# Comparison lanes in PSUM, scatter sums copied out once per set of 40 tiles, and 51 dense blocks beside 1520 gathered tiles

### What is the reference?

```python
h = relu(layernorm(x))
xs, xd = h[src], h[dst]
att = sigmoid(xs @ W_att[:d] + xd @ W_att[d:] + b_att)
messages = (xs @ W_msg + b_msg) * att
aggregated = segment_sum(messages, dst, num_segments=num_nodes)
gi = aggregated @ W_ih.T + b_ih;  gh = h @ W_hh.T + b_hh     # split into r, z, n
r = sigmoid(i_r + h_r);  z = sigmoid(i_z + h_z);  n = tanh(i_n + r * h_n)
h_new = (1 - z) * n + z * h
out = x + gamma * (h_new - mean(h_new)) * rsqrt(var(h_new) + eps) + beta
```

### What was edited?

One block of 128 nodes moves from the dense part to the gathered one: 51 blocks and 1520 tiles in place of 52 and 1480. The rows of lanes for the comparisons are copied once to a PSUM bank, and both comparisons read them there. Their place in SBUF becomes a buffer for the sums of one set. The four groups of a set are summed in four windows of one PSUM bank (before: two banks, one group in each by turns); VectorE copies the 256 columns out at once, when the set's last tile is summed, and adds the four windows to `agg` from SBUF, one in each of four steps. The first scatter of a set is put one tile later, behind that copy. The read of the windows' places into registers moves from a set's first step to the end of its last.

```diff
-BLOCKS = 52
+BLOCKS = 51
-SPARSE = 1480
+SPARSE = 1520
-GROUP_LAG = 3
+SET_LAG = 2
+ADDED_LAG = SET_LAG + GROUPS_S
...
+def scattered_at(t):
+    k, i = t // SET, t % SET
+    if k == 0 or i > 1:
+        return (t,)
+    return ((), (t - 1, t))[i]
...
-        lane_lo = sb("lane_lo", [P, P, 2], BF16)
-        lane_key = sb("lane_key", [P, KEYS], BF16)
+        lanes = sb("lanes", [P, GROUPS_S * WIN])
+        lane_lo = lanes[:, 0:P].bitcast(BF16).rearrange("p (l w) -> p l w", w=2)
+        lane_key = lanes[:, P:P + HI].bitcast(BF16)
+        set_sums = lanes[:, :].rearrange("p (g n) -> p g n", n=WIN)
...
+        def ps_window(g):
+            return ps[:, SP_BANK, (g % GROUPS_S) * WIN:(g % GROUPS_S + 1) * WIN]
+        ps_lanes = ps[:, LANE_BANK, 0:P + HI]
...
             def lo_hots(b, batch):
-                    lo_hot[:, batch % 2, :, :, :], lane_lo[:, :, :].unsqueeze(1).broadcast_to((P, BATCH // 2, P, 2)),
+                    lo_hot[:, batch % 2, :, :, :], ps_lane_lo.bitcast(BF16).rearrange("p (l w) -> p l w", w=2).unsqueeze(1).broadcast_to(
+                        (P, BATCH // 2, P, 2)),
...
             def key_hots(b, batch):
-                    lane_key[:, :].rearrange("p (h w) -> p h w", w=2).unsqueeze(1).broadcast_to((P, BATCH, HI, 2)),
+                    ps_lane_key.bitcast(BF16).rearrange("p (h w) -> p h w", w=2).unsqueeze(1).broadcast_to(
+                        (P, BATCH, HI, 2)),
...
             def add_group(g, base):
-                dve.wait_ge(tiles_summed, g * GROUP + GROUP)
+                dve.wait_ge(sums_kept, g // GROUPS_S + 1)
                 wait_reuse(dve, groups_added, g)
-                nc.vector.tensor_tensor(window, ps[:, SP_BANK + g % 2, 0:WIN], window, ALU.add).then_inc(groups_added, 1)
+                nc.vector.tensor_tensor(window, set_sums[:, g % GROUPS_S, :], window, ALU.add).then_inc(groups_added, 1)
+            def keep_set(k):
+                dve.wait_ge(tiles_summed, (k + 1) * SET)
+                wait_reuse(dve, groups_added, k * GROUPS_S)
+                nc.vector.tensor_copy(lanes[:, :], ps[:, SP_BANK, 0:GROUPS_S * WIN]).then_inc(sums_kept, 1)
...
+            dve.wait_ge(edges_kept, 11)
+            nc.vector.tensor_copy(ps_lanes, lanes[:, 0:P + HI]).then_inc(lanes_kept, 1)
...
                         if t % SET == 0:
                             set_ready(dve, t // SET)
-                            g = max(0, t // GROUP - 1)
-                            bases = dict(enumerate(group_bases(g, GROUPS_S - (t == 0), ENGINE.DVE), g))
+                        if t % SET == SET_LAG - 1 and t > SET:
+                            keep_set(t // SET - 1)
                         mask(t)
-                        if t % GROUP == GROUP_LAG and t > GROUP:
-                            add_group(t // GROUP - 1, bases[t // GROUP - 1])
+                        if t > SET and SET_LAG <= t % SET < ADDED_LAG:
+                            of = t % SET - SET_LAG
+                            add_group((t // SET - 1) * GROUPS_S + of, bases[of])
...
+                    if t is not None and t % SET == SET - 1:
+                        bases = set_bases(t // SET)
...
             def scatter(t):
                 pe.wait_ge(masks_ready, t + 1)
-                if t % GROUP == 0:
-                    wait_reuse(pe, groups_added, g - 1)
-                nc.tensor.matmul(ps[:, SP_BANK + g % 2, 0:WIN], row_ring[:, t % ROWS_RING, 0:D],
+                if t % SET == 0:
+                    wait_reuse(pe, sums_kept, t // SET)
+                nc.tensor.matmul(ps_window(g), row_ring[:, t % ROWS_RING, 0:D],
...
-                        scatter(t)
+                    for of in scattered_at(t) if t is not None else ():
+                        scatter(of)
```

More of the change, by code:

```diff
@@ L71, in groups_before @@
 def groups_before(u, s):
-    return GROUPS if u == BLOCKS and s > LAST_TILES + GROUP_LAG else max(0, tiles_before(u, s) - GROUP_LAG - 1) // GROUP
+    if u == BLOCKS and s > LAST_TILES + ADDED_LAG:
+        return GROUPS
+    return GROUPS_S * (max(0, tiles_before(u, s) - ADDED_LAG) // SET)
+def scattered_at(t):
[3 more added lines that the diff above has]
+    return ((), (t - 1, t))[i]
 def groups_needed(j):
@@ L316, in gnn_program @@
         ps = ctx.enter_context(nc.psum_tensor("ps", [P, 8, 512], F32))
-        AM_BANK, SP_BANK, GRU_BANK = 4, 5, 7
+        AM_BANK, SP_BANK, LANE_BANK, GRU_BANK = 4, 5, 6, 7
         def ps_rows(b, j):
@@ L329, in ps_quad @@
                 "p t (h w) -> p h t w", w=2)
+        def ps_window(g):
+            return ps[:, SP_BANK, (g % GROUPS_S) * WIN:(g % GROUPS_S + 1) * WIN]
+        ps_lanes = ps[:, LANE_BANK, 0:P + HI]
+        ps_lane_lo = ps[:, LANE_BANK, 0:P]
+        ps_lane_key = ps[:, LANE_BANK, P:P + HI]
         def turn_bank(e):
@@ L387, in gnn_program @@
         score_loaded = sems("score_loaded", 2)
+        lanes_kept = sem("lanes_kept")
+        sums_kept = sem("sums_kept")
         gathered = sems("gathered", ROWS_RING)
@@ L662, in _ @@
                         load_x_again(c)
-                    if u == BLOCKS and s == LAST_TILES + GROUP_LAG + 1:
+                    if u == BLOCKS and s == LAST_TILES + ADDED_LAG + 1:
                         sp.wait_ge(groups_added, GROUPS)
@@ L738, in _ @@
                            allow_small_or_imprecise_dtypes=True).then_inc(consts_made, 1)
-            nc.gpsimd.iota(lane_lo[:, :, :], [[1, P], [0, 2]], base=0, channel_multiplier=0,
+            nc.gpsimd.iota(lane_lo, [[1, P], [0, 2]], base=0, channel_multiplier=0,
                            allow_small_or_imprecise_dtypes=True).then_inc(consts_made, 1)
-            nc.gpsimd.iota(lane_key[:, :], [[1, KEYS]], base=0, channel_multiplier=0,
+            nc.gpsimd.iota(lane_key, [[1, KEYS]], base=0, channel_multiplier=0,
                            allow_small_or_imprecise_dtypes=True).then_inc(consts_made, 1)
@@ L1196, in add_group, with set_bases @@
             def add_group(g, base):
-                dve.wait_ge(tiles_summed, g * GROUP + GROUP)
+                dve.wait_ge(sums_kept, g // GROUPS_S + 1)
                 wait_reuse(dve, groups_added, g)
                 window = agg[:, bass.ds(base, WIN)]
-                nc.vector.tensor_tensor(window, ps[:, SP_BANK + g % 2, 0:WIN], window, ALU.add).then_inc(groups_added, 1)
+                nc.vector.tensor_tensor(window, set_sums[:, g % GROUPS_S, :], window, ALU.add).then_inc(groups_added, 1)
+            def set_bases(k):
+                return group_bases(k * GROUPS_S, GROUPS_S, ENGINE.DVE)
+            def keep_set(k):
+                dve.wait_ge(tiles_summed, (k + 1) * SET)
+                wait_reuse(dve, groups_added, k * GROUPS_S)
+                nc.vector.tensor_copy(lanes[:, :], ps[:, SP_BANK, 0:GROUPS_S * WIN]).then_inc(sums_kept, 1)
             def keep_pairs(b, q):
@@ L1234, in gru_new @@
                 nc.vector.bn_stats(bn_all[:, entry, :], new).then_inc(new_done, 1)
+            dve.wait_ge(edges_kept, 11)
+            nc.vector.tensor_copy(ps_lanes, lanes[:, 0:P + HI]).then_inc(lanes_kept, 1)
             keys_ready(dve, 0)
+            dve.wait_ge(lanes_kept, 1)
             lo_hots(0, 0)
             key_hots(0, 0)
-            bases = {}
+            bases = ()
             for u in range(UNITS):
@@ L1247, in _ @@
                             set_ready(dve, t // SET)
-                            g = max(0, t // GROUP - 1)
-                            bases = dict(enumerate(group_bases(g, GROUPS_S - (t == 0), ENGINE.DVE), g))
+                        if t % SET == SET_LAG - 1 and t > SET:
+                            keep_set(t // SET - 1)
                         mask(t)
-                        if t % GROUP == GROUP_LAG and t > GROUP:
-                            add_group(t // GROUP - 1, bases[t // GROUP - 1])
-                    if u == BLOCKS and s == LAST_TILES + GROUP_LAG:
-                        bases = dict(enumerate(group_bases(GROUPS - 1, 1, ENGINE.DVE), GROUPS - 1))
-                        add_group(GROUPS - 1, bases[GROUPS - 1])
+                        if t > SET and SET_LAG <= t % SET < ADDED_LAG:
+                            of = t % SET - SET_LAG
+                            add_group((t // SET - 1) * GROUPS_S + of, bases[of])
+                    if u == BLOCKS and s == LAST_TILES + SET_LAG:
+                        keep_set(SETS - 1)
+                        for of, base in enumerate(bases):
+                            add_group((SETS - 1) * GROUPS_S + of, base)
                     if s == 1 and u > 1:
@@ L1491, in _ @@
                     t = tile_at(u, s)
-                    if t is not None:
-                        scatter(t)
+                    for of in scattered_at(t) if t is not None else ():
+                        scatter(of)
                     if u < BLOCKS and s % PER_BEAT in (0, 2):
```

### What does the profiler show before the change?

One profiled execution on the slowest core, in us unless ns is written; L12 is line 12 of the kernel. 1 busy time (PEld: TensorE's weight loads), 2 busy tenths in 40 slices (PEclk: granted clock), 3 DMA queues, 4 the chain that ended last, 5 costly groups with the idle time before them and its releaser, 6 DMA issues.

```text
span 2607.2 us, 53903 instructions
## 1 busy us (share of the span) xinstructions
PE 2198.3 (84%) x18202; PEld 2073.8 (80%) x18202; DVE 2046.5 (78%) x4413; ACT 2024.4 (78%) x6980; POOL 1612.1 (62%) x1578
## 2 busy tenths in 40 slices
PE   3343899998989898989989888989998989899997
PEld 2332788888888888888888888888888888888887
DVE  3555888888888888888887888888888888887884
ACT  0229878888888888888888888888888888888853
POOL 4334666666666666666666666666666666666660
PEclk8665789999999999999999999999999999999998
DMA  5453222222222222222222222222222222222245
GB/s 143 133 166 89 49 51 52 53 54 52 53 53 54 54 53 52 53 52 54 50 55 51 53 53 55 54 54 53 53 53 54 54 52 55 52 55 51 53 130 172
DMA packets 167472, 171.57 MB, mean 66 GB/s; under 512 B 79461, under 2 KB 131735, under 8 KB 166943
## 3 DMA queue, kind: packets, MB, share of 16 engines
q0 software_dynamic: 49856, 102.96, 18.1%
q1 hardware_dynamic: 114564, 61.63, 9.4%
q10 hardware_dynamic: 2776, 3.52, 0.6%
HBM read 141.32 MB, written 26.65 MB: 64 GB/s over the span
## 4 chain that ended last, share of the span: by engine, by line
PE 55%; DVE 18%; ACT 15%; issue 8%; another core or an unknown queue 3%; DMA 1%; DVEq 0%; ACTq 0%
PE ps L1465 32%; ACT big L910 12%; PE ps L1450 9%; PE ps L1460 7%; DVE big L1209 6%; DVE gate_ring L1193 3%; ACT gate_ring L906 3%; DVE key_hot L1179 2%; PE ps L1471 2%; PE ps L1472 2%; DVE lo_hot L1172 1%; DVE big L1138 1%; PE ps L1473 1%; PE ps L1474 1%
## 5 line engine op out<-in xcount | busy, mean ns | idle before, releaser
L782 POOL DMA_INDIRECT row_ring<-node_table,set_idx x1480 | 1530.1, 1034 | 847.3 <-PE ps L1450 468.4
L910 ACT ACTIVATE big<-set_score,big 128x128 f32<-128x128 f32 x5096 | 1634.6, 389 | 343.1 <-PE ps L1465 295.7
L1465 PE MATMUL ps<-big 128*128 128x128 f32 x10192 | 1468.0, 283 | 8.2 <-issue 7.5
L1465 PEld LDWEIGHTS ps<-big 128*128 128x128 f32 x10192 | 1283.0, 195 | 13.7 <-issue 11.9
L1209 DVE TENSOR_TENSOR big<-ps,big 128x784 f32<-128x784 f32 x832 | 804.9, 967 | 28.3 <-remote 13.8
L1450 PE MATMUL ps<-gate_ring,row_ring 128*128 128x64 f32 x2960 | 569.3, 275 | 208.0 <-DVE gate_ring L1193 104.8
L1450 PEld LDWEIGHTS ps<-gate_ring,row_ring 128*128 128x128 f32 x2960 | 460.0, 196 | 302.1 <-DVE gate_ring L1193 158.0
L1193 DVE SCALAR_TENSOR_TENSOR gate_ring<-lane,set_rel,gate_ring 128x64 f32<-128x64 f32 x1480 | 417.4, 282 | 354.5 <-ACT gate_ring L906 231.9
L906 ACT ACTIVATE gate_ring<-set_win,row_ring 128x64 f32<-128x64 f32 x1480 | 485.0, 335 | 23.5 <-DMA row_ring<-node_table,set_idx 19.6
L1460 PE MATMUL ps<-key_hot,lo_hot 128*128 128x196 bf16 x3328 | 431.2, 252 | 30.6 <-issue 10.1
L1179 DVE TENSOR_TENSOR key_hot<-lane_key,set_key 128x1568 bf16<-128x1568 bf16 x416 | 403.3, 970 | 0.0
(11 more groups left out here) (129 smaller groups left out, 972.5 us busy)
## 6 DMA issues: line engine op xcount, KB each, us to landing
row_ring<-node_table,set_idx POOLq DMA_INDIRECT x1480
big<-in_x_dram SPq DMA_DIRECT2D x48, 256.0 KB
h_blk<-hT_spill SPq DMA_DIRECT2D x97, 64.0 KB
node_table<-big SPq DMA_DIRECT2D x24, 258.0 KB
hT_spill<-big SPq DMA_DIRECT2D x24, 256.0 KB
out_dram<-big SPq DMA_DIRECT2D x24, 256.0 KB
set_win<-dst_scores SPq DMA_DIRECT2D x148, 32.0 KB
set_score<-dst_scores SPq DMA_DIRECT2D x52, 64.0 KB
```

Of the source, the lines that this page charges most:

```text
L782: nc.gpsimd.indirect_dma_start(row_ring[:, t % ROWS_RING, :], None, table, bass.IndirectOffsetOnAxis(ap=set_idx[:, t // SET % 2, t % SET:t ...
L910: return nc.scalar.activation(a_buf[b % 2][:, h, :], set_score[:, b % 2, :], ACT.Sigmoid, bias=m_all[:, h, D:ROW])
L1465: return nc.tensor.matmul(ps[:, AM_BANK, 0:P], m_all[:, h, 0:D], a_buf[b % 2][:, h, :], start=h == 0, stop=h == HI - 1)
```

### How long did it take before?

| | |
|---|---|
| time, median of 3 runs (lowest, highest) | 2600.74 us (2598.59, 2604.77) |
| the profiled execution: its time, its span | 2608.96 us, 2607.2 us |
| busy, share of the span: PE, DVE, ACT, POOL | 84%, 78%, 78%, 62% |
| busy from 1500 to 2000 us: PE, ACT, DVE, POOL | 451.10, 426.18, 412.48, 330.94 us of 500 |
| the chain that ended last, by engine | PE 55%, DVE 18%, ACT 15%, issue 8% |
| PE L1460 (`build`), busy, x3328 | 431.2 us |
| POOL L782, the gathers, x1480 | median 944 ns |

### What was predicted before the run?

PE, ACT and DVE, waiting on each other, were taken to bound the interleaved units together. Their net losses over a busy share of 0.85 gave about -21 us, copies and waiting +6 us: 2586 us, range 2563 to 2622.

### Faster or slower?

The changed kernel takes 51363.52 us (median of 10 runs, 51342.06 to 51381.69) beside 2604.45 us for the kernel before (median of 10 as well): 19.72 times as long, 95% interval 19.70 to 19.74. The prediction was 2586 us, range 2563 to 2622.

A forecast was written before the change was run, and what follows sets the result against it.

The forecast's parts named there:

- the prediction's frame: Whole kernel: time changes by what the interleaved units lose and gain, giving 2586 us; faster 0.68, within 0.2% 0.12, slower 0.20.
- its worst case: Comparisons on DVE: the PSUM operand halves their rate, 11 us more per block, DVE limits at about 50 us a block, 2880 us.
- The sum for the units: Interleaved units: net ACT -18, PE -21, DVE -17 us, divided by a busy share of 0.85, about -21 us.
- the copies and the waiting: DVE's 256-column copy per set, 16 us in all, plus short scatter round trips 37 times: +6 us should show.
- the gathers have room: Gathers for the 40 added tiles: claimed to have room, with no time put down for them.
- 0.28 to 0.38 us on each engine: Each of 40 added tiles: ACT 0.33 us, PE 0.38 us of scatters, DVE 0.28 us of masks.
- 28 to 36 us of engine time: One dense block fewer: ACT loses 31 us, PE 28 and 8 us, DVE 15 and 13 us.
- the comparisons kept their rate: Comparisons on DVE: 0.52 ns per element, twice the fp32 product's rate, taken to hold with lanes in PSUM.
- the rate of the 784-column product: DVE's copy of 256 columns per set: priced at this PSUM-reading product's rate, some 0.42 us, 38 times.

### Why was the prediction wrong?

**Main cause: a fallback that the new block count starts.** 51 blocks of 64 pairs do not fill the columns of 128 queries that set-up uses to find where each pair's edges begin. Of the 64 padded queries 63 lie above the number of nodes, find no row of tiles, and are counted as bad windows; any count above zero sends the kernel through its slow program over all 3125 edge tiles at 15.24 us each. Opening the upper end of the last row of tiles, one constant in set-up, brought the changed kernel from 51364 us to 2616.18 us (1.0213 of before on the same chip). Lowering that end in the kernel before, with its 52 blocks and no padded query, made it 51300.31 us. Both directions are shown.

**The step that failed first** is the prediction's frame: it took the sum of what the interleaved units lose and gain for the change of the whole time, and its worst case was a halved rate of comparisons at 2880 us. The fallback's 48.7 ms stood in it at nothing, without a reason. It never asked what else is sized by the number of blocks. The diff changes that number in one line, the code that reads it lies outside the diff, and a branch that had never been taken is on no page of before. The number itself was open to check by hand: 51 x 64 is no multiple of 128.

**The sum for the units failed too, in sign.** It said that the time follows what the three busy engines lose, about -21 us, that the copies and the waiting add 6, and that "the gathers have room", which put them at nothing. With the fallback gone the change still costs 53 us (2616.18 beside 2563.0 us for the kernel before on the same chip). Of these, lanes and set copies are 5 us (run alone, 2568.18 us); the trade of a block for 40 tiles is the other 48. A kernel with 52 blocks and 1520 tiles had its last dense block's sums 52 us later than the kernel before, and without the 5 us for lanes and set copies, which it has too, that is some 47 us, or 1.2 us a tile, where the sum had 0.28 to 0.38 us on each engine. One dense block fewer then gave back 4 us, a difference of two single executions, where the sum had 28 to 36 us of engine time.

The wrong step is "the gathers have room". With every second gather left out and all else done, the kernel fell from 1.0213 to 0.8829 of before, about 0.48 us for each gather left out, and TensorE, VectorE and ScalarE rose from 82 to 90% busy to 93 to 97%. A unit with one tile more was then 0.4 us longer, where it is 1.2 us longer with all the gathers. So the gathers hold the units back, and that is a good part of what a tile costs. That it is also why a dense block taken away gave back so little is argued and was not tried. The trace of before had the hint: its units with 29 tiles took 45.4 us, those with 28 took 43.9 us.

**What stays open** is how the gathers hold the others back. Late rows are ruled out as far as the traces go: a tile's gate starts a median 10.4 us after its gather instruction ended. GpSimd's own time per gather is an unlikely cause: with the lanes in PSUM a gather took 951 ns on average in place of 1034, some 120 us less in all, and the kernel was no faster. The gate's hand-over is ruled out: made two tiles early, it moved the ratio from 1.0213 to 1.0175 only, with overlapping intervals. TensorE's idle time with no recorded releaser before its scatters fell from 46.3 to 4.9 us with half the gathers, but most of it ends with VectorE's mask of the same tile, so it points to no other cause. Left are an effect of the transfers that the profile does not name, and TensorE's granted clock, which rose from 0.96 to 0.99 with half the gathers; neither was tried apart, and there may be others.

**What held:** the comparisons kept their rate with lanes in PSUM (968 and 684 ns, before 970 and 685), so the case named as the strongest way to a loss did not occur; and 5 us for lanes and set copies together is near the +6 us of the sum. The copy of 256 columns took 420 ns, as the sum had it, but not by its working: the rate of the 784-column product (967 ns) that it names gives 0.32 us.

### What carries over to other kernels?

Before pricing a change of a size, follow that constant through every line that reads it: paddings, parities, and above all guards that select a slow path. A branch that was not taken has no row in a profile, and it can outweigh every row. To price a unit of work in an interleaved loop, compare iterations that hold different amounts of it within one trace; busy shares, and waits put down to an engine, did not show here which stream set the pace.

### What did the runs show of the hardware?

A bf16 comparison with one operand in PSUM and the other in SBUF runs as fast as with both in SBUF: 968 against 970 ns for 1568 elements. The Trainium skill's page "VectorE: DVE Perf Modes" lists `tensor_tensor` with any PSUM operand at one element per cycle in its section "The perf-mode tier table", while its section "Why PSUM operands drop a tier" allows such an operand two per cycle at most; the runs here side with the second.

GpSimd's gathers became shorter on average once the lanes lay in PSUM: mean 1034 ns before, 951 ns in the run with lanes and set copies alone, with medians of 944 and 947 ns, so it is the long ones that went. The traces show when a gather was long. Between 540 and 2540 us of the kernel before, 349 gathers started while one of the two comparisons was running on VectorE, and 214 of them took over 1.1 us; of the 926 others 15 did. With the lanes in PSUM it is none of 452 and 2 of 821. One of the long ones (start, length, engine, instruction):

```profile
1545.66 0.97 DVE L1179 TENSOR_TENSOR key_hot<-lane_key,set_key 128x1568 bf16<-128x1568 bf16 x1
1545.74 1.72 POOL L782 DMA_INDIRECT row_ring<-node_table,set_idx  x1 [0.31 <-issue]
```

That fits the Trainium skill's page "SBUF — State Buffer", section "Who interferes with whom", by which a VectorE instruction with two SBUF inputs contends with a GpSimd instruction that reads SBUF, and one with a single SBUF input, outside the modes that use two ports, does not. The time did not profit: 1.0020 of before.
